# Last layer: one fused output-and-query weight in the attention, shared experts spread over the routed part of the feed-forward

## What was changed

In the attention, `fused_query` multiplies Wo1 by Wq2 once at the stage's start and puts the product in Wo1's place; the bias bo1 Wq2 + bq2 becomes a column. A self job stops at its heads by features (`self_attended` now holds these), and a cross job's query is the product applied to them. The second attention's weights are loaded in the layer before. In the feed-forward, five shared units stay ahead (none between the router's transposes), and one follows every second routed unit until the other 11 are placed. The two shared experts' weights get buffers of their own, and four instead of six buffers serve the routed ones.

```diff
-        Ffn("L3f", 1, True, 2, ACT.Silu, 6, x_blocks=12, router_steps=(2, 3, 4, 5, 6, 7, 8), gaps=(2, 1, 2),
-            split=False)]
+        Ffn("L3f", 1, True, 2, ACT.Silu, 4, x_blocks=12, gaps=(1, 1, 2), split=False, head=5, every=2)]
...
+def fused_query(nc, k, st):
...
+    def on_tensor(pe, out, out_bias):
+        for c in range(KC):
+            for f in range(KC):
+                last = nc.tensor.transpose(out[:, f, c * P:(c + 1) * P], first[:, WO * KC + c, f * P:(f + 1) * P],
+                                           k.ident[:, :])
+        last.then_inc(made, 1)
+        for f in range(KC):
+            for c in range(KC):
+                last = nc.tensor.matmul(out_bias[:, f:f + 1], second[:, WQ * KC + c, f * P:(f + 1) * P],
+                                        k.attn_bcol[:, 8 + c:9 + c], start=(c == 0), stop=(c == KC - 1))
+        last.then_inc(made, 1)
+        pe.wait_ge(copied, 1)
+        for c in range(KC):
+            for f in range(KC):
+                last = nc.tensor.matmul(out[:, c, :], woT[:, f, c * P:(c + 1) * P], second[:, WQ * KC + f, :],
+                                        start=(f == 0), stop=(f == KC - 1))
+        last.then_inc(made, 1)
+
+    def on_scalar(act, out):
+        act.wait_ge(made, 1)
+        nc.scalar.copy(woT[:, :, :], out).then_inc(copied, 1)
+        act.wait_ge(made, 3)
+        nc.scalar.copy(first[:, WO * KC:(WO + 1) * KC, :], out).then_inc(copied, 1)
...
             def project_q(b):
-                W = jobs[b].W
-                if attn_now is not None and b and W is not jobs[b - 1].W:
-                    pe.wait_ge(attn_loaded, 16)
-                pe.wait_ge(xT_copied, b + 1)
+                if from_x(b):
+                    pe.wait_ge(xT_copied, b + 1)
+                    W, at, rows = jobs[b].W, WQ * KC, xT
+                else:
+                    pe.wait_ge(ont_copied, QT * (made_by[b] + 1))
+                    W, at, rows = k.attn_w[1], WO * KC, jobs[b].src[jobs[b].at]
...
-                        project_x(b + 1)
+                        if from_x(b + 1):
+                            project_x(b + 1)
...
-                        if i in (14, 15):
+                        if i in (14, 15) and jobs[b - 2].add:
                             output(b - 2, i - 14)
...
+            if fused:
+                fuse_tensor(pe, pN[0], pN[1][:, 0, 0:KC])
             if jobs[0].kv_self:
                 project_x(0)
...
-    head = len(shared) - f.tail
-    units = shared[:head] + routed + shared[head:]
+    head = len(shared) - f.tail if f.head is None else f.head
+    units, late = shared[:head], shared[head:len(shared) - f.tail]
+    for i, u in enumerate(routed):
+        units.append(u)
+        if late and i % f.every == f.every - 1:
+            units.append(late.pop(0))
+    units += shared[len(shared) - f.tail:]
...
-            early = WB if L2 else f.shared
+            early = 0 if pinned else WB if L2 else f.shared
+            for n in range(pinned):
+                sp.dma_start(wt[WB + n][:, :], wd[E + n, :, :]).then_inc(up_loaded[WB + n], 16)
```

More of the change, by code:

```diff
@@ L62, in __init__ @@
     def __init__(self, name, blocks, gated, shared, func, w_bufs, x_blocks=8, router_steps=(), gaps=(0, 0, 0),
-                 tail=0, combine_at=(), split=True):
+                 tail=0, combine_at=(), split=True, head=None, every=0):
         self.name = name
@@ L73, in __init__ @@
         self.split = split
+        self.head, self.every = head, every
         self.groups = blocks if gated else blocks // 2
@@ L292, in __init__, with on_vector, attention16 @@
         self.causal, self.src, self.dst, self.add, self.mask = mask == "causal", src, dst, dst is None, mask
-def attention16(nc, k, dram, name, jobs, attn_next=None, attn_now=None):
+def fused_query(nc, k, st):
+    first, second = k.attn_w[1], k.attn_w[0]
+    woT, column = st.sb("wo_T", [P, KC, D]), st.sb("query_bias", [P, KC])
+    made, copied, summed = st.sem("fused_made"), st.sem("fused_copied"), st.sem("query_bias_ready")
+    def on_tensor(pe, out, out_bias):
[20 more added lines that the diff above has]
+        nc.scalar.copy(first[:, WO * KC:(WO + 1) * KC, :], out).then_inc(copied, 1)
+    def on_vector(v, out_bias):
+        v.wait_ge(made, 2)
+        nc.vector.tensor_tensor(column[:, :], out_bias, k.attn_bcol[:, 4:4 + KC], ALU.add).then_inc(summed, 1)
+    return on_tensor, on_scalar, on_vector, column, copied, summed
+def attention16(nc, k, dram, name, jobs, attn_next=None, fused=False):
     st = Stage(nc, name)
@@ L365, in attention16, with bias_column @@
                if jobs[b].src is not None and jobs[i].dst is jobs[b].src and jobs[i].at == jobs[b].at}
+    out_no = {b: n for n, b in enumerate(b for b in range(n_jobs) if jobs[b].add)}
+    if fused:
+        fuse_tensor, fuse_scalar, fuse_vector, fused_bias, fused_copied, bias_summed = fused_query(nc, k, st)
     scale = DH ** -0.5
     LASTB = n_jobs - 1
+    def bias_column(b, x, f):
+        if x == 0 and not from_x(b):
+            return fused_bias[:, f:f + 1]
+        at = 4 * jobs[b].bias + 2 * x + f
+        return k.attn_bcol[:, at:at + 1]
     def token_slot(b, i):
@@ L382, in shifted, with from_x, emptied @@
         return (b - 1, i - LAG) if i >= LAG else (b - 2, SLOTS + i - LAG)
+    def from_x(b):
+        return jobs[b].src is None
+    def emptied(eng, b, qt):
+        if jobs[b].add:
+            eng.wait_ge(y_added, QT * out_no[b] + qt + 1)
+        else:
+            eng.wait_ge(ont_copied, QT * b + qt + 1)
     def real(b):
@@ L529, in project_q @@
             def project_q(b):
-                W = jobs[b].W
-                if attn_now is not None and b and W is not jobs[b - 1].W:
-                    pe.wait_ge(attn_loaded, 16)
-                pe.wait_ge(xT_copied, b + 1)
+                if from_x(b):
+                    pe.wait_ge(xT_copied, b + 1)
+                    W, at, rows = jobs[b].W, WQ * KC, xT
+                else:
+                    pe.wait_ge(ont_copied, QT * (made_by[b] + 1))
+                    W, at, rows = k.attn_w[1], WO * KC, jobs[b].src[jobs[b].at]
+                    if b == min(made_by):
+                        pe.wait_ge(fused_copied, 2)
                 for f in range(2):
                     for c in range(KC):
-                        last = nc.tensor.matmul(pM2[1][:, f, :], W[:, WQ * KC + c, f * P:(f + 1) * P], xT[:, c, :],
+                        last = nc.tensor.matmul(pM2[1][:, f, :], W[:, at + c, f * P:(f + 1) * P], rows[:, c, :],
                                                 start=(c == 0), stop=(c == KC - 1))
@@ L571, in token_scores @@
                         pe.wait_ge(rows_set, ROWS)
+                    if b == 0 and fused:
+                        pe.wait_ge(fused_copied, 2)
+                        pe.wait_ge(bias_summed, 1)
                 if n >= 2:
@@ L684, in body @@
                         if real(b - 3):
-                            pe.wait_ge(y_added, QT * (b - 3) + 2)
+                            emptied(pe, b - 3, 1)
                         project_q(b + 1)
                     if i == 3 and real(b - 1):
-                        if ahead:
+                        if ahead and from_x(b + 1):
                             pe.wait_ge(xT_copied, b + 2)
                         elif real(b - 3):
-                            pe.wait_ge(y_added, QT * (b - 3) + 1)
+                            emptied(pe, b - 3, 0)
                         transpose_max(b - 1)
@@ L748, in normalise @@
                     v.wait_ge(xT_ready, b - 1)
-                if jobs[b].src is not None:
-                    v.wait_ge(y_added, QT * (made_by[b] + 1))
                 for t in range(QT):
[L752 to L757, removed]
+                    u = jobs[b].at * QT + t
+                    ins = nc.vector.tensor_scalar(xn[b % 2][:, t, :], k.x[:, u, :], mv[:, 0, u:u + 1],
+                                                  mv[:, 1, u:u + 1], ALU.mult, ALU.add)
                 ins.then_inc(xn_ready, 1)
@@ L769, in take_rest @@
                     for f in range(2):
-                        at = 4 * bias + 2 * x + f
                         ins = nc.vector.scalar_tensor_tensor(out=rest[x][:, f, :], in0=of[:, f, :],
-                                                             scalar=k.attn_bcol[:, at:at + 1], in1=top[:, 0, f, :],
+                                                             scalar=bias_column(b, x, f), in1=top[:, 0, f, :],
                                                              op0=ALU.add, op1=ALU.subtract)
@@ L804, in take_output @@
             def take_output(b, qt):
-                u = QT * b + qt
+                u, at = QT * out_no[b] + qt, QT * jobs[b].at + qt
                 v.wait_ge(y_ready, u + 1)
[L807 to L812, removed]
+                nc.vector.tensor_tensor(k.x[:, at:at + 1, :], k.x[:, at:at + 1, :], pM2[qt][:, 0:1, :], ALU.add)\
+                  .then_inc(y_added, 1)
             def statistics(b):
```

(69 more changed lines are left out.)

26 lines of the change are left out of this document (12 added, 14 removed).

## The program it belongs to

```python
def _mha(xq, xk, xv, Wq, bq, Wk, bk, Wv, bv, Wo, bo, causal):      # 16 heads of 16
    q = xq @ Wq + bq ; k = xk @ Wk + bk ; v = xv @ Wv + bv         # by heads
    w = softmax(mask(q @ k.T / 4, causal))
    return (w @ v) @ Wo + bo
# attention of the last layer: the first one's output is the second one's query
h   = _mha(x, x, x, Wq1, bq1, Wk1, bk1, Wv1, bv1, Wo1, bo1, causal=True)
x  += _mha(h, encoder, encoder, Wq2, bq2, Wk2, bk2, Wv2, bv2, Wo2, bo2, causal=False)   # x above is layer-normed
# feed-forward of the last layer: top 2 of 8 routed experts, and 2 shared experts for all tokens
e(x, w1, w3, w2) = (silu(x @ w1) * (x @ w3)) @ w2                  # 256 -> 128 -> 256
x  += sum over the 2 chosen (gate * e(x, routed)) + sum over both e(x, shared)
```

## Where the time went without the edit

| what | value |
|---|---|
| median of 3 runs (lowest to highest) | 2512.37 us (2509.16 to 2512.84) |
| profiled execution: time / span | 2514.01 us / 2512.2 us |
| TensorE matmul busy | 2243.7 us, 89% of the span |
| VectorE busy | 966.1 us, 38% |
| ScalarE busy | 764.5 us, 30% |
| GpSimd busy | 496.9 us, 20% |
| mean granted TensorE clock | 0.939 |

### Profiler output for the unedited kernel

The page is one execution under the profiler, slowest core; times in us unless marked ns, Lnnn a source line. Parts: engine busy times, 40 slices in busy tenths (PEclk is TensorE's granted clock), DMA queues, the critical chain, the costliest instruction groups (busy, mean ns, idle before and its releaser), DMA issues. The chain is left out here.

```text
span 2512.2 us, 36790 instructions
## 1 busy us (share of the span) xinstructions
PE 2243.7 (89%) x13842; PEld 1764.7 (70%) x13842; DVE 966.1 (38%) x2275; ACT 764.5 (30%) x1735; POOL 496.9 (20%) x650
## 2 busy tenths in 40 slices
PE   5999889998889999996898699999967999998774
PEld 3565678996778899994564588898854666664663
DVE  5555252225434111105565422222234455664523
ACT  1444311221222222231455211111112445555121
POOL 3410011540000222211210111122102211110074
PEclk9999889998889999998899599999987999998897
DMA  7652204882121587856562411122127466561166
GB/s 152 107 85 27 72 27 141 274 276 102 42 95 53 191 269 262 270 211 127 79 77 31 163 52 65 67 97 105 38 80 94 62 77 77 74 82 48 41 200 198
DMA packets 128659, 288.18 MB, mean 115 GB/s; under 512 B 18945, under 2 KB 86789, under 8 KB 117734
## 3 DMA queue, kind: packets, MB, share of 16 engines
q1 hardware_dynamic: 113286, 248.74, 40.7%
q0 software_dynamic: 15200, 37.12, 4.6%
HBM read 207.28 MB, written 31.06 MB: 95 GB/s over the span
## 5 line engine op out<-in xcount | busy, mean ns | idle before, releaser
L1553 PE MATMUL L2f_pU<-L2f_tileT,L2f_weights 128*128 128x256 f32 (+1 forms) x1536 | 284.2, 346 | 2.6 <-DVE L2f_tileT L1638 2.6
L1553 PEld LDWEIGHTS L2f_pU<-L2f_tileT,L2f_weights 128*128 128x128 f32 x1536 | 254.2, 192 | 30.5 <-DVE L2f_tileT L1638 3.2
L789 DVE TENSOR_REDUCE L3a_negmax<-L3a_pN 128x2 f32<-128x512 f32 (+1 forms) x256 | 156.3, 621 | 156.3 <-PE L3a_pN L584 85.7
L1649 DVE TENSOR_TENSOR L2f_hidden<-L2f_gate,L2f_pU 128x256 f32<-128x256 f32 (+1 forms) x192 | 72.3, 377 | 327.7 <-ACT L2f_gate L1917 327.7
L1566 PE MATMUL L1f_pY<-L1f_weights,L1f_hidden 128*128 128x256 f32 x880 | 196.0, 379 | 0.0
L1922 ACT ACTIVATE L1f_hidden<-L1f_pU,L1f_weights 128x128 f32<-128x128 f32 (+1 forms) x304 | 109.8, 412 | 280.3 <-PE L1f_pU L1553 280.3
L1566 PEld LDWEIGHTS L1f_pY<-L1f_weights,L1f_hidden 128*128 128x128 f32 x880 | 164.8, 190 | 21.1
L905 ACT ACTIVATE L3a_probsT<-L3a_pT 128x512 f32<-128x512 f32 (+1 forms) x256 | 137.1, 548 | 91.3 <-PE L3a_pT L618 48.0
L1553 PE MATMUL L1f_pU<-L1f_tileT,L1f_weights 128*128 128x128 f32 (+1 forms) x960 | 142.0, 306 | 0.0
L1566 PE MATMUL L2f_pY<-L2f_weights,L2f_hidden 128*128 128x256 f32 x640 | 141.9, 379 | 0.0
L1917 ACT ACTIVATE L2f_gate<-L2f_pU 128x256 f32<-128x256 f32 (+1 forms) x192 | 66.9, 349 | 238.0 <-PE L2f_pU L1553 238.0
(11 more groups left out here) (659 smaller groups left out, 4020.5 us busy)
## 6 DMA issues: line engine op xcount, KB each, us to landing
L1f_weights<-in_L1f_w SPq DMA_DIRECT2D x32, 1028.0 KB, 6.8
L1f_weights<-in_L1f_w SPq DMA_DIRECT2D x32, 1024.0 KB, 7.2
L0f_weights<-in_L0f_w SPq DMA_DIRECT2D x33, 768.0 KB, 4.9
L2f_weights<-in_L2f_w SPq DMA_DIRECT2D x8, 2048.0 KB, 7.7
L0f_weights<-in_L0f_w SPq DMA_DIRECT2D x33, 384.0 KB, 4.7
L3a_q<-L3a_partsq SPq DMA_DIRECT2D x96, 128.0 KB, 4.6
L3a_k<-L3a_partsk SPq DMA_DIRECT2D x96, 128.0 KB, 6.7
L3f_weights<-in_L3f_w SPq DMA_DIRECT2D x32, 384.0 KB, 3.8
```

The costliest lines, as they stand in the source:

```text
L789: nc.vector.tensor_reduce(negmax[b % 2][:, qt, h0:h0 + 2], pN[n % 2][:, :, 0:keys], AX.X, ALU.max, negate=True).then_inc(max_ready, 1)
L1553: last = nc.tensor.matmul(pU[q % NB][:, half, 0:n], w[:, at:at + P], rows, start=(c == 0), stop=(c == KC - 1))
L1649: nc.vector.tensor_tensor(hid[u.i % 2][:, g, 0:n], gate[q % 2][:, 0:n], pU[q % NB][:, 1, 0:n], ALU.mult).then_inc(h_ready, 1)
```

## Expected

It took TensorE to bound the last attention, and set TensorE's idle time against GpSimd's transfers in the feed-forward's routed part. From 2512 us it took 11 us (attention) and 15 us (feed-forward): 2486 us, range 2475 to 2498.

## Timing with the edit

New time over old: 0.9957, so close to no change.

The changed kernel takes 2503.19 us, the median of 8 runs (2495.55 to 2514.65), beside 2514.69 us before on the same chips: a ratio of 0.9957, 95% interval 0.9936 to 0.9978. By the ratio that is 10.8 us, where 26 us were forecast. The profiled execution spans 2502.5 us. The medians come from several rounds, in which the kernel before had 2513 to 2516 us; ratios are taken against the runs on the same chip.

What follows compares the result with a forecast made beforehand.

Steps and rivals of the forecast that it cites:

- 15 us from the feed-forward: Feed-forward: net gain of about 15 us from moving 11 of 16 shared units into the routed part.
- Each matmul taken out of the attention comes off the time: Last layer's attention, TensorE-paced: matmuls removed from eight self and eight cross jobs save 12.6 us, net about 11.
- The product of the two weights at the start: Start of the last attention: product paid once, where TensorE waits for the layer norm; 1.5 us allowed.
- The front of the feed-forward: Ahead of the routed part: 14 us from units between the router's transposes, 3 us from those before the first gather.
- 30 us of matmuls, 11 us over the idle time: Routed part: eleven units bring 30 us of matmuls against 19 us of idle TensorE, lengthening TensorE's part by 11 us.
- The old tail of sends after 2475 us, some 12 us, was GpSimd's, and most of it runs beneath now.: End of the routed part: GpSimd's sends, some 12 us after 2475 us, would mostly run beneath TensorE's longer part.
- The rival, units in between that hold up sends and gathers: Routed part: all 30 us come on top of 85 us, attention's gain lost to a slow start; 2532 us, slower 0.03.

## Looking back

### Why the prediction was wrong

The prediction was 2486 us: 11 us from the attention, 15 us from the feed-forward. The main cause of the missing gain is one that it did not have at all. The change widens a resident tile by two columns, all tiles behind it move by 32 bytes, and transfers between them slow down. With those tiles at their old places modulo 256 bytes the same change takes 2490.63 us, 0.9912 of the kernel before; as made it takes 2503.19 us, 0.9957. That is 11 us by the ratios, 12.6 us by the medians. In the profiles about half of it lies in the last attention (414.9 us against 408.3) and half in the stages ahead of it, which the change leaves alone: the last attention starts at 1891.7 us against 1885.5. The kernel before, with nothing but that shift, is slower by 0.23% (0.13 to 0.32), some 6 us; whether the shift costs the changed kernel more than that is not clear of noise.

The second cause, 7 to 8 us, is in the feed-forward, which gave 7.1 us instead of 15: some 9 us were counted for a tail of sends behind TensorE's work, and such a tail was not there. So it is in part luck that the kernel at the old addresses lies inside the forecast range of 2475 to 2498 us: its feed-forward gave 7.9 us, and the rest came from an attention that gave 11.5 us and a start of the last layer 3.9 us earlier than in the profile before (two other profiles of kernels with the old addresses have it at 1885.5 and 1887.7 us).

Point by point:

- **"Each matmul taken out of the attention comes off the time", net 11 us.** It held where like is compared with like. At the old addresses the attention went from 419.8 us (423.3 us in a second profile of that code) to 408.3 us. With both kernels shifted it went from 423.9 us to 411.6 to 414.9 us, and the whole kernel, with the old feed-forward, from 2520.26 to 2509.26 us. What the prediction left out is the transfers behind the matmuls. A shorter job leaves its successor's queries and keys less time to land, and TensorE now waits at the jobs' first score matmuls: 7.8 us in all at the old addresses, 9.9 us as made, 2.3 us before. With a quarter of the key bytes the attention shrank to 404.2 us, while the same cut left the old kernel at 1.0003. The old profile had TensorE busy 178 of 180 us, so the landing was hidden just behind its work. In the profiled execution of the changed kernel the clock also fell behind two of these waits; two others with the same attention and the same waits, without such falls in the same jobs, took 3 us less.
- **The product of the two weights at the start, 1.5 us.** It cost 1.1 us at the old addresses: the second job's first scores came 38.8 us (1924.34 - 1885.5) after the stage's start instead of 37.7. As made they came after 41.2 us, and 38.5 us (1931.68 - 1893.2) in the shifted kernel without the product, so 2.7 us are the product's there. Its eight matmuls ran ahead of the first projections and took 3.76 us, where eight of that size take 1.99 us later in the stage; the granted clock was 0.60 from 1894 to 1906 us. Behind the projections, where TensorE waits for transfers anyway, the same scores came after 38.2 us.
- **The front of the feed-forward, 17 us.** Nearly right: the first routed matmul came 61.8 us after the stage's start (2368.41 - 2306.58) instead of 81.5 (2390.68 - 2309.18), 19.7 us earlier.
- **The routed part, "30 us of matmuls, 11 us over the idle time".** The sum came out by luck, as two misses cancel. From 94.5 us it grew by 12 us. The eleven units brought 25.5 us of matmuls (97.7 instead of 72.19), not 30, with the clock at 0.99 instead of 0.95. Of 22 us of idle TensorE, 13 us were used and not 19: the waits of several microseconds for gathered rows were filled, but 8.4 us stayed in 20 short waits of units for their own transposed rows.
- **"The old tail of sends after 2475 us, some 12 us, was GpSimd's, and most of it runs beneath now."** This step failed, and it is the term that was mis-sized. The row of the prediction stopped at 2475 us; the old routed part did not. TensorE had 6.76 us of routed matmuls behind that point, the last ending at 2485.1 us, and the rows were loaded back at 2488.39 us. So 3.3 us lay behind the last matmul, and 3.2 us still do (2474.9 to 2478.08): the some 9 us that the forecast took from this tail were not there. From the first routed matmul to the loading back it is 97.7 us before and 109.7 us after. In sum 19.7 - 12.0 us, less 0.6 us at the last loads and sums: 7.1 us, where 15 us were forecast.
- **The rival, units in between that hold up sends and gathers.** It came in part. GpSimd's transfers cost what they had, but GpSimd waited 16.0 us for finished rows instead of 7.4, and with the 11 units left out the feed-forward was 8.4 us shorter, as the 78 transfers then set the pace again. That is far from the 30 us of the rival.

On the addresses the runs show this order: starts 224, 192 and 0 bytes over a multiple of 256 gave median landings of a key stack of 7.3, 6.9 and 6.3 us, attentions of 414.9, 408.3 and 397.8 us, and kernels of 2503.19, 2490.63 and 2479.53 us. The trace shows in what pieces the stacks travel, here in 48 us of the changed attention with 27 of these transfers of 128 KB:

```profile
DMA packets 4321, 3.98 MB, mean 83 GB/s; under 512 B 439, under 2 KB 4317, under 8 KB 4317
```

Its larger packets carry about 1 KB each, which fits the program: a partition of the parts holds two rows of 512 bytes side by side, and the stack takes them side by side. The Trainium skill (DMA: Bandwidth & Descriptors, How a descriptor splits into AXI transactions) says that a transfer that does not start on a multiple of 256 bytes begins at the boundary below it and pays for the bytes before its start. Counted by its rule, a piece of 1024 bytes costs 39, 38 and 32 beats from these three starts, an estimate by that page. The measured order agrees with it: from 224 to 0 the beats fall by 18%, the median landing by 14% and the busy time of the DMA engines in the last attention by 12% (236 to 207 us). That this rule is the mechanism is not shown, since a grid of 128 bytes would give the same order.

### What to carry to other kernels

Read a diff for what it does to the memory map as well as to the work: a resident tile that grows moved every later tile by 32 bytes, and cost this kernel 6 to 11 us, beside a gain of 10.8. Stages that the change does not touch give it away, since their lengths should be the same: the first attention was 2 us longer. Look where TensorE's last matmul of a stage stands before calling the rest a tail: the edge of a window is not the end of the work. And when the pacing engine gets faster, look for what landed just in time behind it; its idle time is worth only what is not tied to the dependency of each unit.

### What the runs showed of the hardware

Transfers between tiles in the on-chip memory depend on where the tiles start. In the changed kernel, widening one unrelated tile from 10 to 24 columns, so that the stacks start on a multiple of 256 bytes, took 23.7 us off (2503.19 to 2479.53), and the DMA engines were busy for 207 instead of 236 us with the same bytes of the last attention.

A wait of 1.66 us of a TensorE that had been busy for 21 us was followed by 7 us at a granted clock of 0.76, between its two levels of 1.2 and 2.4 GHz on average, and eight projections took 2.68 us instead of 1.99. The Trainium skill (TensorE: Matmul & The Clock Gate, Part 1) says that the clock is set by how busy the engine has been lately; this fall, within 2 us of the wait, agrees. The length of the wait does not decide it alone: behind waits of 1.57 to 1.60 us in three other runs with this attention the clock stayed at 1.00 over the next 7 us.
